# Causal attention of 16 heads: another distribution of maxima, inversions, transposes and rotary works over the half quarters

## What was changed

It moves side works to other half quarters. Maxima 0 to 3 of the next head stand in slot 14 together, 4 in slot 15, 5 and 6 in slot 16, 7 in slot 17, and 12, 14 and 15 of the head itself one slot later or earlier. On VectorE the maxima of a slot come first, then the inversion of denominators and the sum into the output, by tables of their own. Cosines, square sums, the additions of sines, the scaling, the roundings and the inverse roots stand in other slots, and the waits for bank 7 follow the new order. Nothing is computed in another way.

```diff
@@ -150,12 +150,14 @@
     ST, MX, PB, OB, XB = 0, 2, 5, 6, 7
     ident16, identb, mask = const["ident16"], const["identb"], const["mask"]
 
-    MAXIMA = {14: (1, (0, 1)), 15: (1, (2, 3)), 16: (1, (4, 5)), 17: (1, (6, 7)), 18: (1, (8,)), 19: (1, (9,)),
-              0: (0, (10,)), 1: (0, (11,)), 2: (0, (12,)), 4: (0, (13,)), 6: (0, (14,)), 7: (0, (15,))}
+    MAXIMA = {14: (1, (0, 1, 2, 3)), 15: (1, (4,)), 16: (1, (5, 6)), 17: (1, (7,)), 18: (1, (8,)), 19: (1, (9,)),
+              0: (0, (10,)), 1: (0, (11,)), 3: (0, (12,)), 4: (0, (13,)), 5: (0, (14,)), 8: (0, (15,))}
     MAX_BANK = (0, 1, 2, 0, 0, 0, 2, 0) + (0,) * 8
-    TURN_MAX = {18: (1, 0), 0: (0, 1), 3: (0, 2), 9: (0, 3)}
-    DENOMINATOR = {2: (-1, 3), 6: (0, 0), 8: (0, 1), 14: (0, 2)}
-    OUTPUT = {4: (-1, 3), 7: (0, 0), 10: (0, 1), 16: (0, 2)}
+    TURN_MAX = {18: (1, 0), 0: (0, 1), 3: (0, 2), 11: (0, 3)}
+    DENOMINATOR = {1: (-1, 3), 6: (0, 0), 9: (0, 1), 13: (0, 2)}
+    INVERT = {2: (-1, 3), 6: (0, 0), 9: (0, 1), 13: (0, 2)}
+    OUTPUT = {4: (-1, 3), 7: (0, 0), 10: (0, 1), 14: (0, 2)}
+    ADD_OUTPUT = {4: (-1, 3), 7: (0, 0), 11: (0, 1), 14: (0, 2)}
     PROJECT = {9: (0,), 10: (1,), 11: (2,), 12: (3,), 13: (4, 5), 14: (6,), 15: (7,)}
     TURN = {11: 0, 12: 1, 13: 2, 15: 3, 17: 4, 19: 5}
     TURNED_COLS = (("q_hl", 0, 0), ("q_hl", 1, 0), ("k_hh", 0, 3 * HD), ("k_hh", 1, 3 * HD), ("k_lm", 0, 2 * HD), ("k_lm", 1, 2 * HD))
@@ -283,8 +285,10 @@
                     pe.wait_ge(turn_out, 6 * h + 5)
                 elif g == 1:
                     pe.wait_ge(turn_out, 6 * h + 6)
+                elif g == 2:
+                    wait(pe, den_summed, GROUPS * h)
                 else:
-                    wait(pe, den_summed, GROUPS * h + (0 if g == 2 else 2))
+                    pe.wait_ge(y_added, GROUPS * h + 2)
                 rows = ps[:, XB, :].bitcast(F16)
                 for m in range(QG):
                     mm = nc.tensor.transpose(rows[HD:HD + 2, m * P:(m + 1) * P], m2[:, QG * g + m, :], ident16[:])
@@ -296,8 +300,10 @@
                 pe.wait_ge(added, adds_before(h, g + 1))
                 if g == 3:
                     pe.wait_ge(m2_out, min(GROUPS * (h + 1) + 2, GROUPS * HEADS))
+                elif g == 2 and is_head(h + 1):
+                    pe.wait_ge(turn_out, 6 * h + 8)
                 elif g == 2:
-                    wait(pe, turn_out, 6 * min(h + 1, HEADS - 1) + 3)
+                    pe.wait_ge(m2_out, GROUPS * h + 4)
                 wait(pe, y_added, u)
                 for m in range(QG):
                     mm = nc.tensor.transpose(ps[:, XB, m * P:(m + 1) * P], acc[u % 3][:, m * P:(m + 1) * P], const["ident"][:])
@@ -310,10 +316,8 @@
                 pe.wait_ge(rden_ready, u + 1)
                 if g == 3:
                     pe.wait_ge(m2_out, min(GROUPS * (h + 1) + 3, GROUPS * HEADS))
-                elif g == 1:
-                    pe.wait_ge(m2_out, GROUPS * h + 4)
                 elif g == 2 and is_head(h + 1):
-                    pe.wait_ge(turn_out, 6 * h + 10)
+                    pe.wait_ge(turn_out, 6 * h + 9)
                 for m in range(QG):
                     mm = nc.tensor.matmul(ps[:, XB, m * P:(m + 1) * P], oT[u % 2][:, m * P:(m + 1) * P], WoD[:, 1 + h, :], start=True, stop=True)
                 mm.then_inc(y_ready, 1)
@@ -337,14 +341,14 @@
                 what, half, off = TURNED_COLS[n]
                 if n == 0:
                     pe.wait_ge(lo_ready, 2 * h + 1)
-                    wait(pe, y_added, GROUPS * h - 2)
+                    wait(pe, m2_out, GROUPS * h)
                 elif n == 2:
                     pe.wait_ge(hi_ready, 3 * h + 3)
+                    wait(pe, den_summed, GROUPS * h - 1)
                 elif n == 3:
-                    wait(pe, den_summed, GROUPS * h - 1)
+                    wait(pe, y_added, GROUPS * h - 1)
                 elif n == 4:
                     pe.wait_ge(lo_ready, 2 * h + 2)
-                    wait(pe, y_added, GROUPS * h - 1)
                 elif n == 5:
                     pe.wait_ge(m2_out, GROUPS * h + 1)
                 wait(pe, turn_out, 6 * h + n)
@@ -369,8 +373,9 @@
                         project(h + 2, n)
                 if slot in TURN and is_head(h + 1):
                     turn(h + 1, TURN[slot])
-                if len(tiles) > 1 and is_head(h + ahead):
-                    for_maximum(h + ahead, tiles[1])
+                for j in tiles[1:]:
+                    if is_head(h + ahead):
+                        for_maximum(h + ahead, j)
 
             for h in range(-2, HEADS + 1):
                 for q in range(NQ):
@@ -470,10 +475,15 @@
                     turned_out(h + 1, TURN[slot])
                 if slot in (16, 17) and is_head(h + 2):
                     squares(h + 2, slot - 16)
-                if slot in (8, 9, 10) and is_head(h + 1):
-                    high(h + 1, slot - 8)
-                if slot in (14, 18) and is_head(h + 1):
-                    high_queries(h + 1, slot // 18)
+                if slot == 7 and is_head(h + 1):
+                    high(h + 1, 0)
+                if slot == 8 and is_head(h + 1):
+                    high(h + 1, 1)
+                    high(h + 1, 2)
+                if slot == 16 and is_head(h + 1):
+                    high_queries(h + 1, 0)
+                if slot == 1 and is_head(h):
+                    high_queries(h, 1)
 
             for h in range(-2, HEADS + 1):
                 for q in range(NQ):
@@ -569,28 +579,30 @@
 
             def half_quarter(h, slot):
 
-                if slot in DENOMINATOR and is_head(h + DENOMINATOR[slot][0]):
-                    invert(h + DENOMINATOR[slot][0], DENOMINATOR[slot][1])
-                if slot in OUTPUT and is_head(h + OUTPUT[slot][0]):
-                    output(h + OUTPUT[slot][0], OUTPUT[slot][1])
                 ahead, tiles = MAXIMA.get(slot, (0, ()))
                 if is_head(h + ahead):
                     for j in tiles:
                         maximum(h + ahead, j)
                         if j % QG == QG - 1:
                             split_maximum(h + ahead, j // QG)
-                if is_head(h + 2):
-                    if slot in (16, 17):
-                        cosines(h + 2, slot - 16)
-                    if slot in (18, 19):
-                        square_sums(h + 2, slot - 18)
+                if slot in INVERT and is_head(h + INVERT[slot][0]):
+                    invert(h + INVERT[slot][0], INVERT[slot][1])
+                if slot in ADD_OUTPUT and is_head(h + ADD_OUTPUT[slot][0]):
+                    output(h + ADD_OUTPUT[slot][0], ADD_OUTPUT[slot][1])
+                if slot == 16 and is_head(h + 2):
+                    cosines(h + 2, 0)
+                if slot == 0 and is_head(h + 1):
+                    cosines(h + 1, 1)
+                if slot in (17, 19) and is_head(h + 2):
+                    square_sums(h + 2, slot // 19)
                 if is_head(h + 1):
-                    if slot in (1, 3):
-                        rotate(h + 1, slot // 2)
-                    if slot in (5, 8):
-                        scale(h + 1, slot // 8)
-                    if slot in (9, 11):
-                        low(h + 1, slot // 10)
+                    if slot in (2, 3):
+                        rotate(h + 1, slot - 2)
+                    if slot == 6:
+                        scale(h + 1, 0)
+                        scale(h + 1, 1)
+                    if slot in (11, 14):
+                        low(h + 1, slot // 14)
 
             for h in range(-2, HEADS + 1):
                 for slot in range(2 * NQ):
@@ -633,10 +645,11 @@
                     for kt in (QG * r + 2 * (slot % 2), QG * r + 2 * (slot % 2) + 1):
                         if kt > 0:
                             add(h, g, kt)
-                if slot in (16, 17, 18, 19) and is_head(h + 2):
-                    sines(h + 2, slot // 18, slot % 2)
-                if slot == 0 and is_head(h + 1):
-                    inverse_roots(h + 1)
+                if slot in (17, 18, 19) and is_head(h + 2):
+                    for n in {17: (0,), 18: (1, 2), 19: (3,)}[slot]:
+                        sines(h + 2, n // 2, n % 2)
+                if slot == 19 and is_head(h + 2):
+                    inverse_roots(h + 2)
 
             fillings = [(unit[:], 1 / M_UNIT)]
             for n in range(2):
```

## The program it belongs to

```python
q, k, v = to_heads(q), to_heads(k), to_heads(v)      # 16 heads of 64
q = _rmsnorm(q, q_norm_w); k = _rmsnorm(k, k_norm_w)
q = _rope(q, cos, sin);    k = _rope(k, cos, sin)
attn = jnp.einsum('bhtd,bhsd->bhts', q, k) * D ** (-0.5)
attn = jnp.where(causal, attn, -jnp.inf)
attn = jax.nn.softmax(attn.astype(jnp.float32), axis=-1)
out = jnp.einsum('bhts,bhsd->bhtd', attn, v)
return jnp.einsum('bte,ce->btc', out, wo)
```

## Where the time went without the edit

| what | before |
|---|---|
| median of 3 runs | 3096.04 us (3091.24 to 3100.21) |
| the profiled execution's own time | 3103.69 us |
| its span in the trace | 3101.8 us |
| busy over the span | PE 90%, DVE 77%, ACT 57%, POOL 66% |
| busy from 550 to 700 us | PE 137.68, DVE 105.22, ACT 94.19, POOL 127.50 of 150 us |
| inverse roots of a head on GpSimd (L613) | 16 times, first at 54.9, last at 982.5 us, 5.4 us each |
| reductions for the maxima (L499) | 256, 325.6 us busy |
| reductions of the denominators (L518) | 64, 44.2 us busy |

### Profiler output for the unedited kernel

How to read it: one execution, slowest core, us unless ns; L and a number is a source line. 1 busy time by engine, 2 the same in 40 slices (tenths; PEclk the granted TensorE clock), 3 DMA queues, 4 the chain that set the end, 5 groups by cost and what they waited for, 6 DMA issues and landing times. The chain is left out here.

```text
span 3101.8 us, 55024 instructions
## 1 busy us (share of the span) xinstructions
PE 2797.3 (90%) x20032; PEld 1467.5 (47%) x20032; DVE 2403.4 (77%) x2994; ACT 1762.6 (57%) x3685; POOL 2050.0 (66%) x1559
## 2 busy tenths in 40 slices
PE   3889988998889968788769999999999999999799
PEld 2444544444444435545534444444444444444576
DVE  4777677776777479569568888888888888888677
ACT  3556665566655558458435555555555555555587
POOL 4788888888888767347336666666666666666432
PEclk8999999999999989899879999999999999999899
DMA  4000000000000021011000000000000000000100
GB/s 89 1 1 1 1 1 1 1 1 1 1 1 1 1 66 32 26 30 32 26 0 1 1 1 1 1 1 1 1 1 1 1 1 1 1 1 1 29 23 21
DMA packets 44801, 31.49 MB, mean 10 GB/s; under 512 B 24638, under 2 KB 37488, under 8 KB 44528
## 3 DMA queue, kind: packets, MB, share of 16 engines
q1 hardware_dynamic: 44528, 27.91, 3.8%
HBM read 17.41 MB, written 1.05 MB: 6 GB/s over the span
## 5 line engine op out<-in xcount | busy, mean ns | idle before, releaser
L1626 POOL TENSOR_TENSOR at_acc_pool<-at_acc_pool,at_pT 128x512 f32<-128x512 f32 x576 | 742.3, 1289 | 399.7 <-ACT at_pT L1495 371.5
L1495 ACT ACTIVATE at_pT<-ps 128x512 f32<-128x512 f32 x1024 | 556.1, 595 | 395.3 <-PE ps L1412 386.4
L627 POOL TENSOR_TENSOR at_acc<-at_acc,at_pT 128x512 f32<-128x512 f32 (+3 forms) x512 | 626.5, 1224 | 141.9 <-ACT at_pT L400 85.1
L1527 DVE TENSOR_REDUCE at_negm<-ps 128x1 f32<-128x2048 f32 x256 | 586.0, 2289 | 21.8 <-PE ps L1393 8.3
L1421 PE MATMUL ps<-at_pT,V 128*64 128x256 f32 x4096 | 498.5, 385 | 0.7 <-ACT at_pT L1495 0.7
L400 ACT ACTIVATE at_pT<-ps 128x512 f32<-128x512 f32 (+3 forms) x640 | 307.3, 533 | 246.4 <-PE ps L241 174.5
L499 DVE TENSOR_REDUCE at_negm<-ps 128x1 f32<-128x128 f32 (+15 forms) x256 | 325.6, 1282 | 105.0 <-PE ps L276 104.9
L1411 PE MATMUL ps<-at_q_hh,k_hl 128*128 128x512 f16 x1024 | 393.6, 384 | 0.9 <-ACT at_pT L1495 0.9
L1412 PE MATMUL ps<-at_q_ml,k_uh 128*128 128x512 f16 x1024 | 388.9, 380 | 0.0
L1421 PEld LDWEIGHTS ps<-at_pT,V 128*64 128x64 f32 x4096 | 271.3, 136 | 220.2 <-issue 108.1
L259 PE MATMUL ps<-at_pT,at_V 128*64 128x512 f32 (+3 forms) x1280 | 283.6, 546 | 0.6 <-ACT at_pT L400 0.6
(11 more groups left out here) (260 smaller groups left out, 5691.4 us busy)
## 6 DMA issues: line engine op xcount, KB each, us to landing
loc_vs<-loc_v SPq DMA_DIRECT2D x64, 128.0 KB, 2.3
moe_w<-L_ffn_w SPq DMA_DIRECT2D x16, 256.0 KB, 3.0
loc_wqkv<-L_ffn_wqkv SPq DMA_DIRECT2D x3, 768.0 KB
wo<-L_attn_wo SPq DMA_DIRECT2D x2, 512.0 KB
wq<-L_attn_Wq SPq DMA_DIRECT2D x2, 512.0 KB, 9.1
out<-x SPq DMA_DIRECT2D x4, 256.0 KB, 2.4
loc_h<-xf SPq DMA_DIRECT2D x8, 127.0 KB
loc_wo<-L_ffn_wo SPq DMA_DIRECT2D x3, 256.0 KB
```

What stands on the lines that cost most here:

```text
L627: pool.tensor_tensor(mine[:, cols], first[:, cols], pT[(s + kt) % RING][:, cols], ALU.add).then_inc(added, 1)
L1495: nc.scalar.activation(pT[kt % RING][:], ps[:, ST + kt % 2, :], ACT.Exp).then_inc(probs_ready, 1)
L1527: nc.vector.tensor_reduce(negm[u % 2][:, m:m + 1], ps[:, MX:MX + 4, :].rearrange("p b n -> p (b n)"), AX_X, ALU.max, negate=True).then_inc ...
L1626: pool.tensor_tensor(mine[:], first[:], pT[b][:], ALU.add).then_inc(added["pool"], 1)
```

## Timing with the edit

Faster: a run takes 1.2% less time than it did.

The kernel after takes 3061.55 us (3059.70 to 3062.42, 4 runs) against 3096.86 us of the kernel before on the same chip, a ratio of 0.9882 with a 95% interval of 0.987 to 0.9894: 35 us less. Its profiled execution took 3059.70 us, with a span of 3057.8 us. The time lies in the forecast range.

What follows compares the result with a forecast made beforehand. TensorE's idle time bounds the causal attention, until GpSimd's row sums take over. Waits removed (2.5 to 3 us a head) against new chains (1 to 1.5 us) give 1.5 us x 16 = 24 us less: 3072 us, range 3042 to 3102.

Steps and rivals of the forecast that it cites:

- Tile 5's 1.62 us: TensorE's wait where tile 5 follows tile 4 in one half quarter; most of 1.62 us a head was to go.
- tile 12's 0.55 us: Half quarters left free around tiles 12 and 14 were to save about 0.5 us a head.
- the waits of tiles 10 and 11: TensorE's waits of 0.84 and 1.06 us were to stay, with the second square sum still between these tiles.
- tile 9's 0.71 us: Most of 0.71 us was to go by keeping cosines and square sums out of tile 8's half quarter.
- new waits in the chain through the bank of the transposes: Next head's first transpose and group 2's output wait for ScalarE's copies; a cost of 1 to 1.5 us a head.
- the first term: TensorE's waits for reductions of the maxima in causal attention: 2.5 to 3 us less for each of 16 heads.
- The way to the other side: Chained transposes, half quarters 11 to 14, cost 3.5 to 4 us a head; 3112 us; slower by over 0.3%: 0.16.

## Afterwards

### Why the prediction was right

**What bounds the stage.** The forecast took the idle time of TensorE as all that can be won, as it was busy 135.40 of 150 us in the causal attention. This held. In the kernel after it is busy 140.76 of 150 us, a head takes 61.1 us where it took 63.7 in the mean, and the named waits of its products fell by 2.2 us a head (from 5.7 to 3.5), which is most of that difference. GpSimd's row sums did not become the limit: its own waits for exponentials fell from 98.7 to 40.3 us and were not used up. The Trainium skill, "Perfetto Trace Analysis", section "Optimization Strategy", says to look for the gaps on the most used engine and for the semaphore that each waits on; this case's gain was found in just such a list.

**What goes.** The forecast had 2.5 to 3 us a head of waits for the reductions of the maxima going; 3.6 us went (4.9 to 1.3 us a head), so this term of the sum was too small. Tile 5's 1.62 us and tile 12's 0.55 us went as forecast. Tile 8's 0.29 us, which was not counted, went too. Two steps failed. The forecast let the waits of tiles 10 and 11 (0.84 and 1.06 us) stay, because a square sum is still between them; they went too. And it counted on most of tile 9's 0.71 us, which did not go but rose to 0.97 us. So its size came near in part by luck: 1.9 us that it kept went, and 0.7 us that it counted on stayed. (Tiles 8 to 11 stand in four half quarters in a row, not five; five it is with tile 12.)

What both steps overlooked is the short instruction (at_rms, 128x16) that VectorE makes after each square sum. Before, it took 1.09 and 1.17 us in every head, because it began while GpSimd was in an instruction, and ended 0.03 us after that one. With only the slots of the maxima moved, and the square sums where they had been, it took 0.17 and 0.27 us, 1.8 us less in the two, and the waits of tiles 10 and 11 fell by 1.75 us to 0 and 0.15 us. In the full change the first square sum is out of tile 8's half quarter as the forecast had it, but right before it, and the short instruction takes 1.27 us there, 1.1 us more than its shortest: more than the whole 0.97 us of tile 9. With the slots of the denominators, outputs and the fourth maxima row put back, six heads had it at 1.3 us and tile 9 waited 1.65 us, and six had it at 0.17 us and tile 9 waited 0.52 us. So the square sum itself (1.20 us) was not the main part of these waits; what VectorE's short instruction met on GpSimd was. The moment at which it begins came out of the new order; the forecast has nothing on it.

**What comes new.** The forecast put 1 to 1.5 us a head on new waits in the chain through the bank of the transposes; 1.4 us a head came (0.9 to 2.3). Of it the bank of the transposes has 1.5 us (0.5 to 2.0); the projection's wait for tile 15 adds 0.3 us, and a wait for exponentials of 0.4 us went. The size was right, the places only in part. The output of group 2 waits 0.34 us for ScalarE's copy and the first transpose of queries 0.22 us, as said. The largest, 0.76 us, is the denominator of group 2, one slot earlier than before, which now comes before GpSimd has ended its sums (606.09 + 8.93 = 615.02 us, and the transposes start at 615.08); this one was not foreseen.

**The sum.** 24 us were forecast and 35 measured; the difference is nearly all in the 0.6 to 1.1 us a head by which the first term was too small (net 2.2 us a head for 16 heads where 1.5 us were forecast).

**The main cause, and that no part tried alone does it.** The 35 us come from the slots of the maxima, which take away TensorE's waits for their reductions (4.9 to 1.4 us a head with this part alone), together with the other parts, which keep that time from being lost in the bank of the transposes. The largest waits that go with it are tile 5's (1.6 us) and, by way of the short instruction on VectorE, those of tiles 10 and 11 (1.75 us). With the slots of the maxima alone the kernel took 3082.45 us, 16 us less than before, because other waits rose from 0.9 to 3.3 us a head. With everything but them it took 3128.23 us, 29 us more than before. With the slots of the denominators, outputs and the fourth maxima row put back it took 3091.04 us, with the rotary works put back 3074.64 us, and with VectorE's inversions and output sums ahead of the maxima again 3075.18 us.

**The way to the other side.** The forecast's rival was a chain of transposes in slots 11 to 14 costing 3.5 to 4 us a head. It did not come in the full change. The way to a slower kernel did exist, elsewhere: the rotary slots alone gave 3141.86 us. Two scalings in one slot (4.28 us of VectorE) delay the output sum of group 0 to 579.72 us, and the transposes of group 1, which use the same bank, start at 579.87 us after 2.50 us of idle. In the full change that denominator stands one half quarter later and does not wait, and there the same rotary slots are worth 11 to 13 us. That the later slot is what turns the cost into a gain fits this, but was not tried by itself.

### What to carry to other kernels

When engines run fixed programs side by side, sum the named waits of the fullest engine per round and see what a new order does to the whole list: a removed wait uncovers the next one in the same round, and here more than half of 3.4 us a head was lost that way until the other tables followed. Judge such tables together: the slots of the maxima alone were worth -16 us, the rotary slots alone +43 us, and everything but the slots of the maxima +29 us, where all together were worth -35 us. A wait can also hang on the moment at which a short instruction of VectorE meets GpSimd, so compare the lengths of the same small instruction in both traces, not only their places. Where a wait has several semaphores, check the end times of each: the engine that the profile names had been done for 5.7 us in one case here.

### What the runs showed of the hardware

**A short VectorE instruction can wait for GpSimd's running one.** The instruction on 128x16 elements after a square sum takes 0.17 us at its shortest. In the attention (100 to 900 us) of the eight kernels that were traced it took over 0.4 us 141 times, and each of these 141 ended 0.03 or 0.04 us after the end of an instruction of GpSimd. In the kernel before that is 1.9 us a head on VectorE, right between reductions that TensorE waits for.

**TensorE's clock falls within a head after some waits.** Busy time of the run with only the rotary slots moved, in short stretches (the column before the last two is the granted clock):

```profile
577.00:580.00 3.00, 0.50 (x3) 0.17 (x2) 3.00 (x6) 2.88 (x5) 2.71 (x3) 1.00 0.01 3
580.00:584.00 4.00, 4.00 (x13) 1.07 (x13) 3.57 (x5) 0.72 (x1) 2.48 (x2) 0.61 0.00 0
```

After the 2.50 us of idle the granted clock of the next 4 us is 0.61, so most of them ran at the lower of the two levels (1.2 in place of 2.4 GHz), and the eight products with V took 3.30 us where they take 1.94 us otherwise. The same happened after the wait of 1.62 us at 608.05, while in the kernel before a wait of 1.62 us at 583.18 was followed by products of 1.94 us. In that kernel's next head, from 599.32 to 664.53 us, the products at 647.51 after the same wait took 3.33 us, at a granted clock of 0.58 from 647 to 651 us, and this head took 65.21 us and not 63.59. So a wait of this length cost about 1.4 us more than itself in one head and nothing more in the other; what decides between them stays open. In the steady heads of the kernel after (100 to 900 us) the clock is 1.00 in every stretch of 100 us. The Trainium skill, "TensorE: Matmul & The Clock Gate", section "What's actually happening", gives the same two levels, with idle time as what drops it; that agrees with the fall to 0.61 here, while the two waits of 1.62 us, one with a fall and one without, show that the length of a single wait does not settle it.

**An inverse root on GpSimd took 1 us more, by when it started.** It is 5.43 us before and, but for the first heads, 6.41 us after. In the kernel after it starts at 580.89, 0.29 us after VectorE's product of the cosines:

```profile
580.60 1.42 DVE L548 TENSOR_TENSOR at_rot<-at_raw,cosw 128x1024 f32<-128x1024 f32 x1
```

In the run with only the rotary slots moved the root starts first (556.19) and the product falls into it (557.49); the root takes 5.42 us and the product 1.21 us, both undisturbed:

```profile
556.19 5.42 POOL L620 TENSOR_TENSOR at_rinv<-at_rms,minus_half 128x32 f32<-128x32 f32 x1 [0.17 <-DVE at_rms L553]
...
557.49 1.21 DVE L543 TENSOR_TENSOR at_rot<-at_raw,cosw 128x1024 f32<-128x1024 f32 x1
```

The Trainium skill, "SBUF — State Buffer", section "SBUF: two separate sides", says that a VectorE instruction with two inputs in SBUF and a GpSimd instruction that reads SBUF exclude each other, and that the first to start holds the ports to its end. The root that starts second agrees with it (0.98 us longer). The root that starts first does not: VectorE's product ran at its usual length 1.3 us into the root, so here the root did not hold the ports for all of its time.
